# Turning x0 with VectorE's 32x32 transposes instead of TensorE's, for groups 1 to 15

**Profiler page.** How to read it: one execution, slowest core, us unless ns; L and a number is a source line. 1 busy time by engine, 2 the same in 40 slices (tenths; PEclk the granted TensorE clock), 3 DMA queues, 4 the chain that set the end, 5 groups by cost and what they waited for, 6 DMA issues and landing times.

```text
span 690.5 us, 10305 instructions
## 1 busy us (share of the span) xinstructions
PE 662.9 (96%) x2645; PEld 489.1 (71%) x2645; DVE 529.8 (77%) x1376; ACT 444.3 (64%) x1537; POOL 466.5 (68%) x406
## 2 busy tenths in 40 slices
PE   0899999999999999999999999999999999999998
PEld 0566777777777767676677776777777776767776
DVE  2469898888898989898755567888889898989910
ACT  1266867777677868585743555777767786858801
POOL 5778787878787868787653465686878685535600
PEclk9999999999999999999999999999999999999999
DMA  7222236432312232222213002223131212210000
GB/s 235 49 74 64 85 82 220 122 90 49 91 44 58 58 73 67 52 75 60 81 49 90 2 17 51 74 51 90 49 91 44 69 47 63 73 34 2 0 1 0
DMA packets 54762, 45.20 MB, mean 65 GB/s; under 512 B 35129, under 2 KB 37809, under 8 KB 54449
## 3 DMA queue, kind: packets, MB, share of 16 engines
q1 hardware_dynamic: 48659, 39.75, 20.8%
q0 software_dynamic: 5632, 1.33, 2.2%
q10 hardware_dynamic: 414, 3.48, 1.5%
HBM read 9.31 MB, written 0.00 MB: 13 GB/s over the span
## 4 chain that ended last, share of the span: by engine, by line
PE 94%; DMA 2%; DVE 2%; ACT 1%; issue 0%; ACTq 0%; DVEq 0%
PE ps_y L322 22%; PE ps_y L323 22%; PE ps_y L324 21%; PE ps_x L305 13%; PE ps_tail L333 5%; PE ps_z L353 5%; DMA gram<-k 2%; PE ps_tail L346 1%; ACT k_hi L668 1%; PE ps_y L405 1%; DVE prod L517 1%; PE ps_y L467 1%; PE ps_z L391 1%; DVE k_lo L532 0%; PE ps_y L364 0%
## 5 line engine op out<-in xcount | busy, mean ns | idle before, releaser
L487 DVE SCALAR_TENSOR_TENSOR sums<-ps_y,x_g,sums 128x128 f32<-128x128 f32 x1152 | 319.9, 346 | 106.0 <-PE ps_y L324 96.8
L754 POOL TENSOR_TENSOR sums<-sums,scaled 128x512 f32<-128x512 f32 x224 | 289.7, 1293 | 141.5 <-ACT scaled L590 128.4
L590 ACT ACTIVATE scaled<-ps_y,x_g 128x128 f32<-128x128 f32 x896 | 254.0, 387 | 105.4 <-PE ps_y L324 105.4
L322 PE MATMUL ps_y<-k_hi,x_hi 128*128 128x512 f32 x640 | 315.2, 492 | 1.4 <-DVE x_lo L522 1.4
L323 PE MATMUL ps_y<-k_lo,x_hi 128*128 128x512 f32 x640 | 253.6, 396 | 0.0
L324 PE MATMUL ps_y<-k_hi,x_lo 128*128 128x512 f32 x640 | 252.1, 394 | 0.0
L723 POOL DMA_INDIRECT rows_in<-table,idx x176 | 175.9, 1000 | 43.7 <-issue 35.6
L590 ACT ACTIVATE sums<-ps_y,x_g 128x128 f32<-128x128 f32 x512 | 146.6, 372 | 78.1 <-PE ps_y L324 76.9
L322 PEld LDWEIGHTS ps_y<-k_hi,x_hi 128*128 128x128 f32 x640 | 120.2, 188 | 53.4 <-issue 20.5
L323 PEld LDWEIGHTS ps_y<-k_lo,x_hi 128*128 128x128 f32 x640 | 120.6, 188 | 48.4 <-issue 22.9
L324 PEld LDWEIGHTS ps_y<-k_hi,x_lo 128*128 128x128 f32 x640 | 120.5, 188 | 29.5
(11 more groups left out here) (69 smaller groups left out, 163.9 us busy)
## 6 DMA issues: line engine op xcount, KB each, us to landing
second<-x_t SPq DMA_DIRECT2D x108, 240.0 KB, 3.3
first<-x_t SPq DMA_DIRECT2D x45, 80.0 KB
rows_in<-table,idx POOLq DMA_INDIRECT x176, 2.4
gram<-k ACTq DMA_DIRECT2D x1, 2560.0 KB, 14.1
k_sb<-k SPq DMA_DIRECT2D x1, 2560.0 KB, 10.2
x_t<-x_t SPq DMA_DIRECT2D x28, 80.0 KB
blocks<-x_g SPq DMA_DIRECT2D x128, 10.0 KB
x_t<-rows_in SPq DMA_DIRECT2D x28, 27.5 KB
```

Of the source, the lines that this page charges most:

```text
L322: pe.matmul(y[:], hi, k1_hi[:, ks], start=True, stop=False)
L487: dve.scalar_tensor_tensor(out=acc, in0=y, scalar=s, in1=acc, op0=ALU.mult, op1=ALU.add).then_inc(mac_done, 1)
L590: ins = act.activation(dst[:, i * H:(i + 1) * H], ps_y[q % YR][:, i * H:(i + 1) * H], ACT.Copy, scale=x0_g[:, g % GR * DG + j, n * MB + i: ...
L754: pool.tensor_tensor(dst, dst, scaled[:, add % SR, :], ALU.add).then_inc(pool_added, 1)
```

**Starting point.**

| | before |
|---|---|
| time, median of 3 runs | 689.85 us (689.38 to 690.73) |
| the profiled execution, time / span | 692.44 / 690.5 us |
| TensorE matmuls busy | 662.9 us (96%) |
| VectorE busy | 529.8 us (77%) |
| ScalarE busy | 444.3 us (64%) |
| GpSimd busy | 466.5 us (68%) |
| TensorE's share of the chain that ended last | 94% |
| TensorE's transposes (L346) in that chain | 0.7% of the span |

**Reference program.**

```python
e = jnp.stack([tbl_0[ids[:, 0]], ..., tbl_39[ids[:, 39]]], axis=1)   # (512, 40, 16)
x = x0
for k in (k0, k1, k2):                       # k: (128, H, 40)
    x = jnp.einsum('bhd,bmd,ohm->bod', x, x0, k)
    outputs.append(jnp.sum(x, axis=-1))
...
h = jnp.maximum(h @ W_top1 + b_top1, 0.0)
h = jnp.maximum(h @ W_top2 + b_top2, 0.0)
y = h @ W_top3
```

**Change tried.** For groups 1 to 15, TensorE's four transposes and ScalarE's copy are gone. VectorE does eight 32x32-block transposes of 32 partitions x 128 columns from `x0_t` straight into `x0_g`, one behind each of the banks 7 to 14 of the group before. Group 0 keeps the old way. `x0_g` is padded from 40 to 64 columns per tile, so its rows of 40 stand 64 apart; `y_sb` moves into the tensor of `dense_sb`. The semaphore `x0g_ready` now counts 1 + 8 per group, and the waits on it follow.

```diff
+QUAD = 32
-X0B_Q = [12 if g == TURN + 1 else 8 for g in range(G)]
+X0G_Q = tuple(range(7, 15))
+XW = 2 * QUAD
+NQD = P // QUAD
+TURNS = 2 * NQD
...
-        x0_g = sb("x0_g", [P, GR * DG, M])
+        x0_g = sb("x0_g", [P, GR * DG, XW])
...
             def scatter(g):
                 sp.wait_ge(gathered[g % 2], 16 * TG * (g // 2 + 1))
-                sp.wait_ge(x0g_full, g - 1)
+                if g == 2:
+                    sp.wait_ge(x0g_full, 1)
+                sp.wait_ge(x0g_ready, 1 + (g - 2) * TURNS)
...
             def lay_blocks(g):
-                sp.wait_ge(x0g_ready, g + 1)
+                sp.wait_ge(x0g_ready, 1 + g * TURNS)
...
@@ TensorE
-                    if g + 1 < G and q == X0B_Q[g]:
-                        x0_blocks(g + 1, grams)
-                        x0_groups = g + 2
...
@@ VectorE
+            def x0_turn(g, i):
+                half, i = i // NQD, i % NQD
+                if g == 1:
+                    dve.wait_ge(x0_copied, 2)
+                else:
+                    dve.wait_ge(x0m_in, 16 * SH * (g - 1))
+                    dve.wait_ge(x0r_in, 16 * SH * (g - 1))
+                if g >= GR:
+                    dve.wait_ge(mac_done, (g - GR + 1) * NV * MB)
+                    dve.wait_ge(scaled_ready, (g - GR + 1) * NS)
+                    dve.wait_ge(blocks_in[g % 2], 16 * KB * (g // 2 - 1))
+                k0 = g % GR * DG
+                rows = slice(half * QUAD, (half + 1) * QUAD)
+                src = x0_t[rows, g % 2, :].rearrange("m (k i c) -> m k i c", k=DG, c=QUAD)[:, :, i, :]
+                dst = x0_g[i * QUAD:(i + 1) * QUAD, k0:k0 + DG, half * QUAD:(half + 1) * QUAD]
+                dve.transpose(dst, src).then_inc(x0g_ready, 1)
...
-                dve.wait_ge(x0g_ready, g + 1)
+                dve.wait_ge(x0g_ready, 1 + g * TURNS)
...
                         reduce_x2(g * DG + q // NB - 1)
+                    if g + 1 < G and q in X0G_Q:
+                        x0_turn(g + 1, X0G_Q.index(q))
...
@@ ScalarE
-                act.wait_ge(x0g_ready, g + 1)
+                act.wait_ge(x0g_ready, 1 + g * TURNS)
...
-                    if g + 1 < G and q == X0B_Q[g] + 2:
-                        x0g_out(g + 1)
```

More of the change, by code:

```diff
@@ L105, in build @@
         mask = sb("mask", [P, KB])
-        dense_sb = sb("dense_sb", [ND, B])
+        dense_y = sb("dense_y", [2 * QUAD, B])
+        dense_sb, y_sb = dense_y[0:ND], dense_y[QUAD:QUAD + 1]
         ids_sb = sb("ids_sb", [ROWS, G * TG], I32)
@@ L128, in build @@
         h2_sb = sb("h2_sb", [P, O2, HB])
-        y_sb = sb("y_sb", [1, B])
         k1_stage = gram[:].rearrange("h m b -> h (m b)")[:, 0:M * H]
@@ L245, in lay_blocks @@
                     sp.dma_start(blocks[own, g % 2, :, i * GM:i * GM + M],
-                                 x0_g[own, k0:k0 + DG, :]).then_inc(blocks_in[g % 2], 16)
+                                 x0_g[own, k0:k0 + DG, 0:M]).then_inc(blocks_in[g % 2], 16)
             def store_y(h):
@@ L324, in bank, with gram_block @@
                 pe.matmul(y[:], lo, k1_hi[:, ks], start=False, stop=True).then_inc(full, 1)
-            def gram_block(n, x0_groups):
+            def gram_block(n):
                 g, k = n // DG, n % DG
@@ L329, in gram_block @@
                 pe.wait_ge(blocks_in[g % 2], 16 * KB * (g // 2 + 1))
-                pe.wait_ge(x0g_ready, x0_groups)
+                pe.wait_ge(x0g_ready, 1)
                 if n:
@@ L334, in gram_block, with x0_blocks @@
                           start=True, stop=True).then_inc(gram_full, 1)
[L336 to L344, removed]
+            def x0_blocks():
+                pe.wait_ge(x0_copied, 1)
                 for k in range(DG):
-                    ins = pe.transpose(ps_tail[:, k * M:(k + 1) * M], x0_t[0:M, g % 2, k * P:(k + 1) * P], ident[0:M, 0:M])
+                    ins = pe.transpose(ps_tail[:, k * M:(k + 1) * M], x0_t[0:M, 0, k * P:(k + 1) * P], ident[0:M, 0:M])
                 ins.then_inc(x0g_full, 1)
@@ L400, in mlp3 @@
                 ins.then_inc(y_full, 1)
-            grams = 0
             pe.wait_ge(k1h_ready, 1)
@@ L415, in _ @@
                 if t == PICKED:
-                    x0_blocks(0, 0)
+                    x0_blocks()
                 pair_matmul(0, t)
             for g in range(G):
-                x0_groups = g + 1
                 for q in range(NQ):
@@ L425, in _ @@
                         pair_matmul(g + 1, PAIR_Q.index(q))
-                    if g + 1 < G and q == X0B_Q[g]:
-                        x0_blocks(g + 1, grams)
-                        x0_groups = g + 2
                     for at, n in GRAM[g]:
                         if at == q:
-                            gram_block(n, x0_groups)
-                            grams = n + 1
+                            gram_block(n)
                     if g == TURN and 0 <= q - LAYER3_Q < LAYER3_STEPS:
@@ L445, in _ @@
                             mlp3(0, O2)
-            gram_block(NT - 2, G)
+            gram_block(NT - 2)
             for o in range(O1):
@@ L453, in _ @@
                 mlp1_z0(1, o, ps_h1[o][:, 0:HB])
-            gram_block(NT - 1, G)
+            gram_block(NT - 1)
             pe.wait_ge(y_ready, 1)
@@ L596, in x0_out, with x0g_out @@
                 act.activation(x0_t[:, g, :], src[:], ACT.Copy).then_inc(x0_copied, 1)
[L598 to L605, removed]
+            def x0g_out():
+                act.wait_ge(x0g_full, 1)
+                act.activation(x0_g[:, 0:DG, 0:M], ps_tail[:, 0:DG * M].rearrange("p (k m) -> p k m", k=DG),
                                ACT.Copy).then_inc(x0g_ready, 1)
@@ L671, in _ @@
             act.activation(first[:], ps_x1[0:ROWS, :], ACT.Copy).then_inc(first_copied, 1)
-            x0g_out(0)
+            x0g_out()
             x1_high(0)
```

**Forecast.** The prediction took TensorE to bound the kernel where the change acts: 689.85 us less 8.4 us for removed transposes plus 2.5 us of waits at bank 22 gave 684.0, stated as 684.5 us, range 681 to 692 us.

**After the run.** The edit cost 1.3% of the run time.

The changed kernel takes 699.2 us (median of 4 runs, 698.84 to 699.54) against 689.76 us before (4 runs), measured on the same chip: 1.0128 times as long, 95% interval 1.0113 to 1.0142. It is 9.4 us slower.

A forecast was written before the change was run, and what follows sets the result against it.

The forecast's parts named there:

- Eight turns at about 0.22 us, 1.76 us in all: VectorE, behind banks 7 to 14: each added transpose was estimated at 0.22 us, 1.76 us for the eight of a group.
- Transposes do not overlap their neighbours: VectorE: the reason given for the slower outcome, each transpose taking 0.33 us, unlike multiply-adds, which overlap.
- About 1.55 us of slack before bank 22: VectorE up to bank 17's multiply-adds: 2.08 us of slack less 0.56 us, about 1.55 us for eight transposes.
- TensorE wins 0.56 us per group, 15 groups, 8.4 us: TensorE behind bank 8: removing the transposes saves 0.56 us a group, 8.4 us in 15 groups.
- Groups 0, 8 and 9 lose nothing: Bank 22: it waits about 0.2 us in the 12 ordinary groups, 2.5 us in all, but not in these three.
- the rival: Transposes take 0.33 us each, bank 22 waits 1.1 us in 12 groups, kernel about 694.5 us; chance of slower 0.19.
- The sync queue holds up nothing: Sync queue: it lays the blocks only after later products, so the later transposes hold up nothing there; no cost counted.

**Why the prediction was wrong.**

The forecast was 684.5 us, 5 us faster; the kernel became 9.4 us slower, beyond the range that ended at 692 us.

The main cause is that VectorE's eight transposes per group stand ahead of the one place where VectorE had little in hand, and cost it more than that. In the changed kernel TensorE reaches bank 22 of an ordinary group (1 to 7 and 10 to 14) while VectorE is still behind with bank 17, whose PSUM buffer it needs. The distance to bank 22 grew by 0.92 us, and all waits of a group for VectorE sum to 1.49 us against 0.56 us won; 0.25 us of the 1.49, at bank 12, come from the removal alone. With VectorE's transposes left out for the later groups an ordinary group took 36.50 us, with them 37.75 us. With all eight kept, but placed behind banks 27 to 33 (and the sync queue reordered so that its loads do not wait for them), it took 36.50 us and the kernel 682.5 us.

- **"Eight turns at about 0.22 us, 1.76 us in all": the step that failed.** The eight transposes (turns) cost VectorE 2.9 us, 0.36 us each (9.67 us for the stretch from the reading of bank 7 to that of bank 17, against 6.76 us of work without them). I had taken 0.28 us, a quarter of the 1.13 us of four multiply-adds over the same 128 columns, as an upper bound. But multiply-adds overlap: each is recorded with 0.346 us, and twelve in a row took 3.19 us, 0.26 us from one start to the next. A transpose is recorded with 0.30 us. Seven of the eight in a group start 0.03 us after the work before them has ended, and what follows any of them starts no sooner than 0.03 us after its end. So each takes 0.33 us of VectorE's time, and three times a group the four multiply-adds ahead of one take 1.16 us instead of 1.04.
- **"Transposes do not overlap their neighbours": true of seven in eight, for a reason that stays open.** The first transpose of a group did overlap: it started 0.08 to 0.09 us before the multiply-adds ahead of it ended, in all 15 groups. It is the only one that reads and writes from partition 0 on, as the multiply-adds do; every other one starts its reading or its writing at another partition than the instruction ahead of it. No run kept the partitions the same, so whether their change is what costs the overlap is not shown. With the overlap of the first one throughout, a transpose would take some 0.30 - 0.09 = 0.21 us, an estimate, and that is near the 0.22 us of the forecast.
- **Waits and access time.** Leaving out the redundant semaphore waits ahead of the transposes changed nothing (698.9 us, the same distances). The Trainium skill, VectorE: DVE Perf Modes, section The DRAIN you can't avoid, says that semaphores between VectorE's instructions cost nothing extra. This case agrees as far as the waits go; the signals stayed in both kernels. The Trainium skill, Perfetto Trace Analysis, section Optimizing Scalar/DVE Operations, gives about 60 ns of access per VectorE instruction on SBUF; with the 128 columns at the 0.96 GHz of that page's section Engine Utilization that would be an estimate of 0.19 us per transpose. The measured 0.33 us from one transpose to the next is far above it.
- **"About 1.55 us of slack before bank 22": the right place, and nearly the right size.** The idle times of 0.22, 0.98 and 0.88 us less the 0.56 us by which TensorE comes earlier are 1.52 us. TensorE then lost 0.25 us of its lead at bank 12, so the slack was 1.8 us. The 2.9 us of the transposes exceed it by 1.1 us, and the distances up to bank 22 did grow by 1.14 us through them (0.92 us at bank 22, 0.22 us around banks 16 and 19); with the late second pass of bank 22 it is 1.25 us. With only four of the eight transposes made (1.4 us) bank 22 did not wait and a group lost only 0.16 us, at bank 16, which the sum had not looked at.
- **"TensorE wins 0.56 us per group, 15 groups, 8.4 us": the size of the hole is right, the gain is not.** Bank 8 to bank 10 did become 0.56 us shorter. But without any transposes on VectorE a group gained only 0.32 us, since a wait at bank 12 for the reading of bank 7, which the tile sum at bank 6 delays, then costs 0.25 us. I had looked for slack at bank 22 only.
- **"Groups 0, 8 and 9 lose nothing": not group 0.** Group 0 lost 0.51 us of its 0.57, again at bank 22. Group 8 won 2.4 us, 1.9 more than counted: its Gram matmul at bank 10 no longer waits for ScalarE's copy out of `ps_tail` (1.63 us idle in the kernel before). I had called that copy off the path without looking at group 8.
- **The sum.** 12 ordinary groups x 0.93 us, less 2.4, 0.6 and 0.1 us in groups 8, 9 and 0, is 8.1 us, the profiled distance. The rest of the 9.4 us lies within what the ends of an execution vary.
- **"If each turn takes 0.33 us because transposes do not overlap their neighbours, about 694.5 us": the rival named the price rightly**, 0.33 us from turn to turn and 0.36 us with what they cost the multiply-adds. The kernel took 4.7 us more than the rival gave. I gave slower 0.19.
- **"The sync queue holds up nothing": nearly.** ScalarE waited once, 2.0 us in group 2 (0.6 us before), for a transfer of x0, and TensorE waited for ScalarE at bank 18 there; the group took the same 37.75 us as the others. But the change stands close to a bound: with the transposes behind banks 27 to 33 and the queue's order kept, ScalarE waited 53.8 us for late loads and the kernel took 740.9 us.

**What to carry to other kernels.**

Work moved to an engine that is idle a quarter of the time is free only if the slack at each place where the bounding engine takes over a buffer is larger than it; sum the idle time up to the next such place, for the first one too, not over the group. For an operation that the trace does not have, take the recorded duration of a neighbour, not its distance to the next, as the price: overlap is not given. And whatever a queue that issues in order waits for, delays all that stands behind it; move such a wait behind the loads that others need before moving the work that ends it.

**What the runs showed of the hardware that was not expected.**

VectorE's 32x32 transposes of 32 partitions x 128 columns (f32, SBUF to SBUF) take 0.30 us each and follow each other at 0.32 to 0.34 us from start to start, without overlap, while multiply-adds of 128 columns that are recorded with 0.346 us follow each other at 0.26 us. What of the 0.30 us is fixed and what grows with the columns was not tried.

Only the first transpose of a group started before the work ahead of it had ended, by 0.07 to 0.10 us, in every group of all six kernels that have these transposes, whether multiply-adds or a product stood ahead. All others started 0.03 us after. Only the first one reads and writes from partition 0 on, like the work ahead of it. An order of the transposes in which fewer change the partition was not tried.
